# Expert results combined by an adding scatter, in a decoder kernel on one core

## Chip, cores and metric

The kernel runs on 1 core of one Trainium2 chip. The metric is the device time of one execution in microseconds. The runs shown of the kernel before took 854.76, 855.57 and 856.16 us; their median is 855.57.

## The reference

A two-layer decoder over x of shape (8, 256, 256), that is 2048 tokens of 256 values. The change touches its last stage alone, a mixture of 14 experts of which each token uses two:

```python
def _L1_ffn_ref(h, gate_w, w1, b1, w2, b2):
    x = h.reshape(Bb * Ss, Dd)
    probs = jax.nn.softmax(x @ gate_w.T, axis=-1)
    top2_p, top2_i = jax.lax.top_k(probs, 2)
    w = top2_p / jnp.maximum(top2_p.sum(-1, keepdims=True), 1e-10)
    hh = jax.nn.gelu(jnp.einsum('nd,edf->nef', x, w1) + b1, approximate=False)
    all_out = jnp.einsum('nef,efd->ned', hh, w2) + b2
    out0 = all_out[n, top2_i[:, 0]]
    out1 = all_out[n, top2_i[:, 1]]
    moe_out = w[:, 0:1] * out0 + w[:, 1:2] * out1
    return jnp.clip(x + moe_out, -100.0, 100.0).reshape(Bb, Ss, Dd)
x = x + _L1_ffn_ref(_layernorm(x, axis=-1), ...)
```

Each expert is a 256 by 512 and a 512 by 256 matrix with a GELU between them. The stage's input is the normalised x, and it is added once to the two weighted results before the clip.

## The kernel before

Six stages run one after the other; `experts` (from L1881) is the last. x stays in SBUF as 16 tiles of 128 tokens. All engines' programs are written by hand, each in its own order, and meet at semaphores; `over_batches` unrolls a list of phases with lags into a software pipeline.

**Start of the stage.** The eight pairs of token tiles are normalised, turned by TensorE and multiplied by the gate. ScalarE's queue stores the normalised rows to the DRAM tensor `normalised`. SyncE (`sync`, from L1973) loads the two expert weight arrays (in four parts, one of them issued early in the program), then waits until the rows are stored and loads the second bias `b2` over the place where they lay.

**Routing.** VectorE picks the two best experts of each token and gives each of the 4096 choices a place in a list that is grouped by expert, each group padded to whole tiles of 128. The list has `TILES` = 45 tiles. TensorE (L2036) inverts it by a matmul with one-hot arrays: for each place of each tile it gives the token and the weight. The first choice of token n is written as n - 4096 and the second as n - 2048, and an empty place is 0. VectorE adds 4096 (L2221) and has `dest`: n for a first choice, 2048 + n for a second, and 4096, out of bounds, for an empty place. L2222 to L2224 make the weight, the mark of a first choice and the token's number, and release GpSimd and ScalarE (`s_dest`).

**The loop over 45 tiles.** For tile j:

- GpSimd gathers 128 rows of `normalised` by the token numbers (`fetch`, L2270), into a ring of four buffers.
- TensorE turns them (L2048), VectorE copies them to SBUF (L2232) and copies the tile's expert matrix beside them (L2230).
- TensorE makes the hidden layer (L2058), ScalarE applies GELU (L2115), TensorE makes the output (L2068).
- VectorE adds the second bias (L2238), multiplies by the weight and adds the tile's own rows where it is a first choice (L2243). ScalarE has scaled those by the mark (`own_rows`, L2124).
- GpSimd scatters the 128 rows of results to the DRAM tensor `results` of 4096 + 128 rows, by `dest` (`send`, L2279). Rows of a place out of bounds are dropped.

GpSimd's order is fixed: four gathers, and then for each j the gather of tile j + 4 and the scatter of tile j. The result buffer `res` has two halves. VectorE's L2243 for tile j waits until the scatter of tile j - 2 has landed, by one semaphore for even and one for odd tiles (`s_back`). A scatter does not wait for the one before it.

**The tail.** When all scatters have landed, SyncE loads for each of eight batches both choices' rows (16 loads, L1988), GpSimd adds the two (L2290), VectorE clips (L2253) and adds to x (L2255), and SyncE stores the batch (L1997), after it has issued all the loads.

Of the kernel before, what the change touches and what calls it, by code (L numbers as in the profile page):

```python
# [14 lines left out]
F32 = mybir.dt.float32  # L15
# [7 lines left out]
P = 128  # L23
# [14 lines left out]
def wait(eng, sem, value):  # L38

    if not (isinstance(value, int) and value <= 0):  # L40
        eng.wait_ge(sem, value)
# [89 lines left out]
class Core:  # L131
# [15 lines left out]
    def sem(self, name):  # L147

        s = (self.stage_sems or self.ctx).enter_context(self.nc.semaphore(name))
        if self.stage_sems is not None:  # L150
            self.given.append(s)
        return s
# [1728 lines left out]
def experts(c, x, w):  # L1881
# [6 lines left out]
    w2 = c.take([P, E, NFF, D])  # L1888
    w1 = c.take([P, E, NC, FF])
    xd = c.nc.dram_tensor("normalised", (N_TOK, D), F32, kind="Internal").ap()  # L1890
    ys = c.nc.dram_tensor("results", (2 * N_TOK + P, D), F32, kind="Internal").ap()
    work.used = 0
    ln = LayerNorm(c, "moe")

    def place_small():

        early.clear()
        b = Weights()
        b.xn = early.take([P, TT, D])
        b.b2 = b.xn.rearrange("p t d -> p (t d)")[:, 0:E * D].rearrange("p (e d) -> p e d", e=E)  # L1900
        b.gate = early.take([P, NC, GATE_COLS])
        b.b1T = early.take([P, E, NFF])
        b.xnT = early.take([P, 2, NC, S])
        b.own = early.take([P, 2, D])
        b.sum = early.take([P, 2, D])
        b.w1s = early.take([P, 2, NC, FF])
        b.xsT = early.take([P, 2, NC, P])
        at = work.used
        b.hT = work.take([P, 2, NFF, P])
        b.res = work.take([P, 2, D])  # L1910
        end, work.used = work.used, at
        b.where = work.take([P, 2, HALF, 2, TILES])
        assert work.used <= end, (work.used, end)
        work.used = end
        b.dest, b.token = work.take([P, TILES], I32), work.take([P, TILES], I32)
        b.weight, b.is_first = work.take([P, TILES]), work.take([P, TILES])
        b.shift = work.take([P, 2, NT])
        b.at_place = b.w1s.rearrange("p a n f -> p (a n f)").rearrange("p (a t m) -> p a t m", a=2, t=HALF)
        return b
# [35 lines left out]
    s_place, s_where, s_found, s_dest = sem("places"), sem("where"), sem("found"), sem("dest")  # L1955
    s_rows = [sem(f"rows{k}") for k in range(ROWS_RING)]
    s_T, s_xsT, s_w1s, s_h, s_g, s_o, s_res = [sem(n) for n in ("T", "xsT", "w1s", "h", "g", "o", "res")]
    s_back = [sem("back0"), sem("back1")]
    s_own, s_sum, s_both = sem("own_rows"), sem("sum"), sem("both_choices")
    s_load = [sem(f"results_loaded{b}") for b in range(NB)]  # L1960
    s_ch, s_fin = sem("finish_chain"), sem("finished")
    s_exp = sem("expert_table")

    earlier = lambda j, par: j * 8 - 8 * par
    wide = lambda v: v.rearrange("p a b -> p (a b)")
    tw = lambda v: v.unsqueeze(2).broadcast_to([P, TT, E])
    ew = lambda v: v.unsqueeze(1).broadcast_to([P, TT, E])
# [5 lines left out]
    def sync(sp):  # L1973
        sp.wait_ge(s_zero, 1)
        sp.dma_start(b_.gate[:, :, 0:E], c.ins["L1_ffn_gate_wT"].rearrange("(n p) e -> p n e", p=P)).then_inc(s_small, 16)
        sp.dma_start(b_.b1T[:, :, :], c.ins["L1_ffn_b1"].rearrange("p (e f) -> p e f", e=E)).then_inc(s_small, 16)
        sp.dma_start(w1[:, 0:LATE], c.ins["L1_ffn_w1"][0:LATE].rearrange("e (k p) f -> p e k f", p=P)).then_inc(s_w, 16)
        for e0, e1 in ((0, E // 2), (E // 2, E)):
            sp.dma_start(w2[:, e0:e1], c.ins["L1_ffn_w2"][e0:e1].rearrange("e (k p) d -> p e k d", p=P)).then_inc(s_w, 16)
        sp.wait_ge(s_stored, 16 * NB)  # L1980
        sp.dma_start(b_.b2.rearrange("p e d -> p (e d)"),
                     c.ins["L1_ffn_b2"].rearrange("e d -> (e d)").partition_broadcast(P)).then_inc(s_b2, 16)

        sp.wait_ge(s_back[0], 16 * ((TILES + 1) // 2))
        sp.wait_ge(s_back[1], 16 * (TILES // 2))
        for b in range(NB):
            for k in range(2):
                sp.dma_start(back[:, k, b * NT:(b + 1) * NT],  # L1988
                             ys[k * N_TOK + b * S:k * N_TOK + (b + 1) * S].rearrange("(t p) d -> p t d", p=P)).then_inc(s_load[b], 16)
        for b in range(NB):  # L1990
            store(sp, b)

    back = w1.rearrange("p e k f -> p (e k f)")[:, 0:2 * TT * D].rearrange("p (k t d) -> p k t d", k=2, t=TT)

    def store(sp, b):
        sp.wait_ge(s_fin, b + 1)
# [79 lines left out]
    def expert_of(eng, j):  # L2076

        at = bass.ds(j, 1) if not isinstance(j, int) else slice(j, j + 1)
        return eng.value_load(exp_i[0:1, at], min_val=0, max_val=E - 1)
# [48 lines left out]

    def vector(dve):
        dve.memset(b_.gate[:, :, :], 0.0).then_inc(s_zero, 1)  # L2130
        statistics = ln.statistics(dve, x)

        def keep_logits(b, par):
# [85 lines left out]
        dve.wait_ge(s_found, 4)  # L2219
        found = banks[3][:, 0:2 * TILES].rearrange("p (c j) -> p c j", c=2)  # L2220
        link(dve.tensor_scalar(b_.dest[:, :], found[:, 0, :], float(2 * N_TOK), None, ALU.add))  # L2221
        dve.tensor_copy(b_.weight[:, :], found[:, 1, :])  # L2222
        dve.tensor_scalar(b_.is_first[:, :], b_.dest[:, :], N_TOK, None, ALU.is_lt)
        dve.tensor_scalar(b_.token[:, :], b_.dest[:, :], N_TOK - 1, None, ALU.bitwise_and).then_inc(s_dest, 1)  # L2224
        dve.wait_ge(s_exp, 1)
# [8 lines left out]
        def results(j, par):  # L2234
            at = bass.ds(j, 1) if not isinstance(j, int) else slice(j, j + 1)
            e = expert_of(dve, j)
            dve.wait_ge(s_o, j + 1)
            dve.tensor_tensor(b_.sum[:, par].unsqueeze(1), banks[4 + par][:, 0:D].unsqueeze(1), b_.b2[:, bass.ds(e, 1)],  # L2238
                              ALU.add).then_inc(s_sum, 1)
            dve.wait_ge(s_sum, j + 1)  # L2240
            dve.wait_ge(s_own, j + 1)
            wait(dve, s_back[par], earlier(j, par))
            dve.scalar_tensor_tensor(out=b_.res[:, par], in0=b_.sum[:, par], scalar=b_.weight[:, at], in1=b_.own[:, par],  # L2243
                                     op0=ALU.mult, op1=ALU.add).then_inc(s_res, 1)

# [2 lines left out]
        over_batches(dve, [(0, take_rows), (2, results)], depth=4, n=TILES)  # L2248

        for b in range(NB):  # L2250
            dve.wait_ge(s_both, b + 1)
            xb, f = x[:, b * NT:(b + 1) * NT], back[:, 0, b * NT:(b + 1) * NT]
            dve.tensor_scalar(f, f, -100.0, 100.0, ALU.max, ALU.min).then_inc(s_ch, 1)  # L2253
            dve.wait_ge(s_ch, b + 1)
            dve.tensor_tensor(xb, f, xb, ALU.add).then_inc(s_fin, 1)  # L2255

    def gpsimd(pool):
# [18 lines left out]
            fetch(j)  # L2276
        def send(j):
            pool.wait_ge(s_res, j + 1)
            pool.indirect_dma_start(ys, bass.IndirectOffsetOnAxis(ap=b_.dest[:, j:j + 1], axis=0),  # L2279
                                    b_.res[:, j % 2], None, bounds_check=2 * N_TOK - 1, oob_is_err=False).then_inc(s_back[j % 2], 16)  # L2280

        for j in range(TILES):
            if j + ROWS_RING < TILES:
                fetch(j + ROWS_RING)
            send(j)

        for b in range(NB):
            pool.wait_ge(s_load[b], 32)
            f, g = [back[:, k, b * NT:(b + 1) * NT] for k in range(2)]
            pool.tensor_tensor(f, f, g, ALU.add).then_inc(s_both, 1)  # L2290

    return {"norm": ln, "tensor": tensor, "scalar": scalar, "vector": vector, "gpsimd": gpsimd, "sync": sync,
            "early_sync": early_sync}
# [100 lines left out]
```

## Time and profile before

| what | value |
|---|---|
| median of three runs | 855.57 us |
| the profiled execution's own time | 850.73 us |
| its span in the profile | 849.0 us |
| mean granted TensorE clock | 0.904 |
| TensorE busy | 663.8 us, 78% of the span |
| VectorE busy | 493.9 us, 58% |
| ScalarE busy | 346.1 us, 41% |
| GpSimd busy | 271.1 us, 32% |
| 45 gathers on GpSimd | 44.9 us |
| 45 scatters on GpSimd | 59.0 us |

All rows come from the one profiled execution, which was 4.84 us faster than the median of the runs. Differences between instructions are read from its clock, which starts at the span's start. An indirect DMA has two lengths: the time in which GpSimd works on it, and the time from its start until its data have landed, which the views by line give in a line of their own. Engines are PE (TensorE matmuls), PEld (its weight loads), DVE (VectorE), ACT (ScalarE), POOL (GpSimd) and SP (SyncE).

### The profile page before, as it was taken

What the parts mean: (1) busy time and instruction counts of PE and PEld (TensorE: products, weight loads), DVE (VectorE), ACT (ScalarE), POOL (GpSimd) and SP (SyncE); (2) the same over time, 40 slices, a digit from 0 to 9 for tenths busy, and PEclk for the clock granted to TensorE, in tenths of its full rate; (3) what the DMA queues carried; (4) which work ended last, traced back from release to release, by engine and by line L of the source; (5) the groups of instructions that cost most, each with busy time, mean ns of one, the idle gap of its engine ahead of it and who ended that gap; (6) DMA issues with size and microseconds to landing.
All of it is one profiled execution on the core that took longest, in us unless ns stands there. A gap on an engine that the chain in (4) does not pass through costs nothing.

```text
span 849.0 us, 16590 instructions
## 1 busy us (share of the span) xinstructions
PE 663.8 (78%) x4781; PEld 512.4 (60%) x4782; DVE 493.9 (58%) x1664; ACT 346.1 (41%) x844; POOL 271.1 (32%) x331
## 2 busy tenths in 40 slices
PE   4888975688888888699787986662747999999960
PEld 2566653465566655366665654442746999999950
DVE  3688763567766564254676547776473555555536
ACT  1344434155555555355321366762302434434420
POOL 4212212122233212231102103335202566656535
PEclk9999987699999999699998999995556999999995
DMA  9400001322222220600000000001951121212217
GB/s 278 90 1 1 0 1 59 116 68 80 73 79 74 76 86 3 245 4 0 20 25 8 1 1 2 1 2 54 377 203 32 59 64 64 63 60 64 62 44 262
DMA packets 56344, 59.46 MB, mean 70 GB/s; under 512 B 11769, under 2 KB 50110, under 8 KB 56160
## 3 DMA queue, kind: packets, MB, share of 16 engines
q1 hardware_dynamic: 49024, 46.39, 16.9%
q0 software_dynamic: 5088, 10.30, 4.1%
q10 hardware_dynamic: 2176, 2.10, 0.7%
q8 instruction: 26, 0.43, 0.2%
q14 instruction: 30, 0.25, 0.1%
HBM read 36.54 MB, written 10.09 MB: 55 GB/s over the span
## 4 chain that ended last, share of the span: by engine, by line
PE 34%; DVE 9%; issue 8%; POOL 5%; DMA 2%; ACT 1%; POOLq 1%; DVEq 0%; SPq 0%; ACTq 0%
PE bank L2058 9%; PE bank L2068 8%; POOL work L1855 3%; PE bank L1238 2%; DVE work L1778 2%; PE bank L1610 2%; PE bank L2036 2%; PE bank L296 1%; PE bank L1246 1%; PE bank L2013 1%; DMA early<-normalised,work 1%; PE bank L2048 1%; PE bank L1229 1%; POOL work L262 1%; PE bank L1254 1%
## 5 line engine op out<-in xcount | busy, mean ns | idle before, releaser
L262 POOL TENSOR_TENSOR work<-work,minus_half 128x2 f32<-128x2 f32 x42 | 29.7, 708 | 192.1 <-DVE work L231 191.9
L2115 ACT ACTIVATE work<-bank,early 128x128 f32<-128x128 f32 x180 | 51.5, 369 | 95.9 <-PE bank L2058 95.9
L2058 PE MATMUL bank<-early 128*128 128x128 f32 x720 | 89.1, 278 | 0.0
L2068 PE MATMUL bank<-work 128*128 x360 | 85.1, 380 | 0.7 <-ACT work L2115 0.7
L2058 PEld LDWEIGHTS bank<-early 128*128 128x128 f32 x720 | 85.4, 195 | 0.1
L2279 POOL DMA_INDIRECT results<-work x45 | 59.0, 1312 | 56.1 <-DVE work L2243 54.8
L1053 ACT ACTIVATE work<-bank 128x384 f32<-128x384 f32 x128 | 59.8, 492 | 40.7 <-PE bank L953 39.7
L2068 PEld LDWEIGHTS bank<-work 128*128 128x128 f32 x360 | 65.0, 190 | 8.0 <-issue 0.9
L2270 POOL DMA_INDIRECT early<-normalised,work x45 | 44.9, 997 | 59.5 <-DVE work L2224 40.0
L296 PE MATMUL bank<-ident,work 128*128 128x128 f32 x224 | 38.3, 298 | 25.4 <-DVE work L243 7.5
L243 DVE TENSOR_SCALAR work<-x,work 128x256 f32<-128x256 f32 (+1 forms) x84 | 38.6, 502 | 27.9 <-POOL work L262 27.7
L1697 ACT ACTIVATE work<-bank,work 128x256 f32<-128x256 f32 (+1 forms) x128 | 43.3, 423 | 26.7 <-PE bank L1602 26.7
L1119 DVE CUSTOM_DVE_ANT_0 work<-bank,causal 128x256 f32<-128x256 f32 x128 | 53.8, 420 | 0.4 <-issue 0.4
L296 PEld LDWEIGHTS bank<-ident,work 128*128 128x128 f32 x224 | 28.1, 152 | 34.7 <-issue 12.0
L1117 DVE CUSTOM_DVE_ANT_0 work<-bank,causal 128x128 f32<-128x128 f32 x128 | 36.6, 286 | 19.5 <-PE bank L936 18.1
L2230 DVE COPY early<-work 128x1024 f32 x45 | 31.4, 697 | 28.5 <-issue 14.6
L1610 PE MATMUL bank<-work,early 32*128 32x256 f32 (+1 forms) x256 | 30.2, 354 | 22.5 <-DVE work L1778 22.3
L2238 DVE TENSOR_TENSOR early<-bank,early 128x256 f32<-128x256 f32 x45 | 19.1, 425 | 49.0 <-PE bank L2068 49.0
L1855 POOL TENSOR_TENSOR work<-work,minus_half 128x16 f32<-128x16 f32 x8 | 23.3, 2915 | 69.0 <-DVE work L1805 69.0
L1610 PEld LDWEIGHTS bank<-work,early 32*128 32x128 f32 x256 | 22.3, 188 | 32.3 <-DVE work L1778 30.5
L935 PE MATMUL bank<-work 96*128 96x128 bf16 x128 | 29.7, 233 | 15.4 <-DVE work L1119 10.1
L1778 DVE SCALAR_TENSOR_TENSOR work<-bank,work 128x384 f32<-128x384 f32 x64 | 32.7, 552 | 14.4 <-PE bank L1610 14.1
(323 smaller groups left out, 1584.1 us busy)
## 6 DMA issues: line engine op xcount, KB each, us to landing
work<-work SPq DMA_DIRECT2D x208, 64.0 KB, 2.6
work<-in_L_ffn_w SPq DMA_DIRECT2D x2, 3584.0 KB, 30.0
work<-in_L_ffn_w SPq DMA_DIRECT2D x1, 5120.0 KB, 16.5
work<-results SPq DMA_DIRECT2D x16, 256.0 KB, 5.8
early<-in_ctx_T SPq DMA_DIRECT2D x2, 1024.0 KB, 11.2
work<-in_ctx_T SPq DMA_DIRECT2D x8, 256.0 KB, 2.7
work<-in_L_ffn_w SPq DMA_DIRECT2D x1, 2048.0 KB, 11.1
normalised<-early ACTq DMA_DIRECT2D x8, 256.0 KB, 6.4
```

The source lines that it names most:

```text
L296: ins = pe.transpose(bank[:, c * S + t * P:c * S + (t + 1) * P], src[:, t, c * P:(c + 1) * P], ident[:, :])
L1053: act.activation(pt[:, n % PT_RING, :], b_st[n % 3][:, 0:3 * P], ACT.Exp, scale=SCALE).then_inc(s_exp, 1)
L1119: dve.tensor_tensor_reduce(out=junk[:, n % 2, P:3 * P], in0=bank[:, P:3 * P], in1=c.causal[:, P:3 * P], scale=1.0, scalar=NEG, op0=ALU.mul ...
L1610: ins = pe.matmul(b_qk[j][:, t * S:t * S + S - t * P], k, q, start=True, stop=True)
L1697: ins = act.activation(slot[:, cols], bank[:, cols], ACT.Exp, bias=bias)
L1778: dve.scalar_tensor_tensor(out=ct[:, h % CT_RING, :], in0=b_qk[j][:, 0:3 * P], scalar=SCALE, in1=dt[:, h % DT_RING, :], op0=ALU.mult, op1= ...
L1855: pool.tensor_tensor(rr, var, c.minus_half[:, 0:NT * H], ALU.pow).then_inc(s_rr, 1)
L2058: ins = pe.matmul(b_h[par][:, f * P:(f + 1) * P], b_.w1s[:, par, n, f * P:(f + 1) * P], b_.xsT[:, par, n, :], start=(n == 0), stop=(n == N ...
L2068: ins = pe.matmul(b_o[par][:, 0:D], b_.hT[:, par, f, :], w2[:, bass.ds(e, 1), f, :].rearrange("p a d -> p (a d)"), start=(f == 0), stop=(f ...
L2115: ins = act.activation(b_.hT[:, par, f, :], banks[2 + par][:, f * P:(f + 1) * P], ACT.Gelu, bias=b_.b1T[:, bass.ds(e, 1), f])
L2270: pool.indirect_dma_start(b_.rows[:, j % ROWS_RING, :], None, xd, bass.IndirectOffsetOnAxis(ap=b_.token[:, j:j + 1], axis=0)).then_inc(s_r ...
L2279: pool.indirect_dma_start(ys, bass.IndirectOffsetOnAxis(ap=b_.dest[:, j:j + 1], axis=0), b_.res[:, j % 2], None, bounds_check=2 * N_TOK - ...
```

## The change

`results` has one row for each token. It is filled with zeros by a DMA of SyncE, from a buffer that VectorE has cleared. The scatter adds its rows to what is there (`compute_op=ALU.add`), and a new index `row` sends both choices of token n to row n, with 2048 for an empty place; it takes VectorE two more instructions, one of them behind a completed one. As two tiles can add to the same row, each scatter waits for the landing of the one before it. The two semaphores of the landings become one, and VectorE's wait for tile j - 2 goes by it. One array is loaded at the end, in eight loads, each of which VectorE waits for itself, and GpSimd's adds are gone.

```diff
@@ -1888,7 +1888,7 @@
     w2 = c.take([P, E, NFF, D])
     w1 = c.take([P, E, NC, FF])
     xd = c.nc.dram_tensor("normalised", (N_TOK, D), F32, kind="Internal").ap()
-    ys = c.nc.dram_tensor("results", (2 * N_TOK + P, D), F32, kind="Internal").ap()
+    ys = c.nc.dram_tensor("results", (N_TOK, D), F32, kind="Internal").ap()
     work.used = 0
     ln = LayerNorm(c, "moe")
 
@@ -1912,7 +1912,8 @@
         b.where = work.take([P, 2, HALF, 2, TILES])
         assert work.used <= end, (work.used, end)
         work.used = end
-        b.dest, b.token = work.take([P, TILES], I32), work.take([P, TILES], I32)
+        b.dest, b.token, b.row = [work.take([P, TILES], I32) for _ in range(3)]
+        b.back = work.take([P, TILES])
         b.weight, b.is_first = work.take([P, TILES]), work.take([P, TILES])
         b.shift = work.take([P, 2, NT])
         b.at_place = b.w1s.rearrange("p a n f -> p (a n f)").rearrange("p (a t m) -> p a t m", a=2, t=HALF)
@@ -1955,13 +1956,12 @@
     s_place, s_where, s_found, s_dest = sem("places"), sem("where"), sem("found"), sem("dest")
     s_rows = [sem(f"rows{k}") for k in range(ROWS_RING)]
     s_T, s_xsT, s_w1s, s_h, s_g, s_o, s_res = [sem(n) for n in ("T", "xsT", "w1s", "h", "g", "o", "res")]
-    s_back = [sem("back0"), sem("back1")]
-    s_own, s_sum, s_both = sem("own_rows"), sem("sum"), sem("both_choices")
+    s_back, s_blank, s_empty = sem("back"), sem("blank"), sem("results_empty")
+    s_own, s_sum = sem("own_rows"), sem("sum")
     s_load = [sem(f"results_loaded{b}") for b in range(NB)]
     s_ch, s_fin = sem("finish_chain"), sem("finished")
     s_exp = sem("expert_table")
 
-    earlier = lambda j, par: j * 8 - 8 * par
     wide = lambda v: v.rearrange("p a b -> p (a b)")
     tw = lambda v: v.unsqueeze(2).broadcast_to([P, TT, E])
     ew = lambda v: v.unsqueeze(1).broadcast_to([P, TT, E])
@@ -1981,16 +1981,18 @@
         sp.dma_start(b_.b2.rearrange("p e d -> p (e d)"),
                      c.ins["L1_ffn_b2"].rearrange("e d -> (e d)").partition_broadcast(P)).then_inc(s_b2, 16)
 
-        sp.wait_ge(s_back[0], 16 * ((TILES + 1) // 2))
-        sp.wait_ge(s_back[1], 16 * (TILES // 2))
+        sp.wait_ge(s_blank, 1)
+        sp.dma_start(ys.rearrange("(t p) d -> p t d", p=P),
+                     b_.sum[:, 0:1].broadcast_to([P, TT, D])).then_inc(s_empty, 16)
+
+        sp.wait_ge(s_back, 16 * TILES)
         for b in range(NB):
-            for k in range(2):
-                sp.dma_start(back[:, k, b * NT:(b + 1) * NT],
-                             ys[k * N_TOK + b * S:k * N_TOK + (b + 1) * S].rearrange("(t p) d -> p t d", p=P)).then_inc(s_load[b], 16)
+            sp.dma_start(back[:, b * NT:(b + 1) * NT],
+                         ys[b * S:(b + 1) * S].rearrange("(t p) d -> p t d", p=P)).then_inc(s_load[b], 16)
         for b in range(NB):
             store(sp, b)
 
-    back = w1.rearrange("p e k f -> p (e k f)")[:, 0:2 * TT * D].rearrange("p (k t d) -> p k t d", k=2, t=TT)
+    back = w1.rearrange("p e k f -> p (e k f)")[:, 0:TT * D].rearrange("p (t d) -> p t d", t=TT)
 
     def store(sp, b):
         sp.wait_ge(s_fin, b + 1)
@@ -2128,6 +2130,7 @@
 
     def vector(dve):
         dve.memset(b_.gate[:, :, :], 0.0).then_inc(s_zero, 1)
+        dve.memset(b_.sum[:, 0], 0.0).then_inc(s_blank, 1)
         statistics = ln.statistics(dve, x)
 
         def keep_logits(b, par):
@@ -2219,7 +2222,10 @@
         dve.wait_ge(s_found, 4)
         found = banks[3][:, 0:2 * TILES].rearrange("p (c j) -> p c j", c=2)
         link(dve.tensor_scalar(b_.dest[:, :], found[:, 0, :], float(2 * N_TOK), None, ALU.add))
-        dve.tensor_copy(b_.weight[:, :], found[:, 1, :])
+        dve.tensor_scalar(b_.back[:, :], found[:, 0, :], float(-N_TOK), float(-N_TOK), ALU.is_ge, ALU.mult)
+        link(dve.tensor_copy(b_.weight[:, :], found[:, 1, :]))
+        dve.scalar_tensor_tensor(out=b_.row[:, :], in0=found[:, 0, :], scalar=float(2 * N_TOK), in1=b_.back[:, :],
+                                 op0=ALU.add, op1=ALU.add)
         dve.tensor_scalar(b_.is_first[:, :], b_.dest[:, :], N_TOK, None, ALU.is_lt)
         dve.tensor_scalar(b_.token[:, :], b_.dest[:, :], N_TOK - 1, None, ALU.bitwise_and).then_inc(s_dest, 1)
         dve.wait_ge(s_exp, 1)
@@ -2234,12 +2240,13 @@
         def results(j, par):
             at = bass.ds(j, 1) if not isinstance(j, int) else slice(j, j + 1)
             e = expert_of(dve, j)
+            wait_once(dve, j, s_empty, 16)
             dve.wait_ge(s_o, j + 1)
             dve.tensor_tensor(b_.sum[:, par].unsqueeze(1), banks[4 + par][:, 0:D].unsqueeze(1), b_.b2[:, bass.ds(e, 1)],
                               ALU.add).then_inc(s_sum, 1)
             dve.wait_ge(s_sum, j + 1)
             dve.wait_ge(s_own, j + 1)
-            wait(dve, s_back[par], earlier(j, par))
+            wait(dve, s_back, 16 * j - 16)
             dve.scalar_tensor_tensor(out=b_.res[:, par], in0=b_.sum[:, par], scalar=b_.weight[:, at], in1=b_.own[:, par],
                                      op0=ALU.mult, op1=ALU.add).then_inc(s_res, 1)
 
@@ -2248,8 +2255,8 @@
         over_batches(dve, [(0, take_rows), (2, results)], depth=4, n=TILES)
 
         for b in range(NB):
-            dve.wait_ge(s_both, b + 1)
-            xb, f = x[:, b * NT:(b + 1) * NT], back[:, 0, b * NT:(b + 1) * NT]
+            dve.wait_ge(s_load[b], 16)
+            xb, f = x[:, b * NT:(b + 1) * NT], back[:, b * NT:(b + 1) * NT]
             dve.tensor_scalar(f, f, -100.0, 100.0, ALU.max, ALU.min).then_inc(s_ch, 1)
             dve.wait_ge(s_ch, b + 1)
             dve.tensor_tensor(xb, f, xb, ALU.add).then_inc(s_fin, 1)
@@ -2276,18 +2283,16 @@
             fetch(j)
         def send(j):
             pool.wait_ge(s_res, j + 1)
-            pool.indirect_dma_start(ys, bass.IndirectOffsetOnAxis(ap=b_.dest[:, j:j + 1], axis=0),
-                                    b_.res[:, j % 2], None, bounds_check=2 * N_TOK - 1, oob_is_err=False).then_inc(s_back[j % 2], 16)
-
+            wait(pool, s_back, 16 * j)
+            pool.indirect_dma_start(ys, bass.IndirectOffsetOnAxis(ap=b_.row[:, j:j + 1], axis=0),
+                                    b_.res[:, j % 2], None, bounds_check=N_TOK - 1, oob_is_err=False,
+                                    compute_op=ALU.add).then_inc(s_back, 16)
+
+        pool.wait_ge(s_empty, 16)
         for j in range(TILES):
             if j + ROWS_RING < TILES:
                 fetch(j + ROWS_RING)
             send(j)
-
-        for b in range(NB):
-            pool.wait_ge(s_load[b], 32)
-            f, g = [back[:, k, b * NT:(b + 1) * NT] for k in range(2)]
-            pool.tensor_tensor(f, f, g, ALU.add).then_inc(s_both, 1)
 
     return {"norm": ln, "tensor": tensor, "scalar": scalar, "vector": vector, "gpsimd": gpsimd, "sync": sync,
             "early_sync": early_sync}
```

## Rows read from the trace of the kernel before

**Rows 1.** The page: TensorE busy and its clock, 40 equal slices of the span.

```profile
PE   4888975688888888699787986662747999999960
...
PEclk9999987699999999699998999995556999999995
```

**Rows 2.** Stretches: length, busy PE, PEld, DVE, ACT, POOL, clock, DMA share, GB/s.

```profile
643.00:658.00 15.00, 9.66 (x59) 8.85 (x60) 3.90 (x8) 4.26 (x11) 5.74 (x5) 0.72 0.16 45
658.00:822.00 164.00, 162.05 (x1113) 148.72 (x1111) 83.47 (x173) 66.17 (x215) 97.16 (x84) 1.00 0.19 58
822.00:849.00 27.00, 0.00 (x0) 0.00 (x0) 13.59 (x16) 0.00 (x0) 11.92 (x9) 0.57 0.71 233
...
606.00:628.00 22.00, 5.79 (x36) 5.34 (x34) 15.72 (x50) 0.99 (x2) 0.00 (x0) 0.50 1.02 357
628.00:643.00 15.00, 13.94 (x64) 13.73 (x64) 10.04 (x19) 0.00 (x0) 0.00 (x0) 0.50 0.00 0
```

**Rows 3.** Timeline of one tile of the loop: start, us, engine, line, operation.

```profile
692.44 1.53 POOL L2279 DMA_INDIRECT results<-work  x1 [1.22 <-DVE work L2243]
...
694.12 1.95 PE L2058 MATMUL bank<-early 128*128 128x128 f32 x16
...
694.88 0.48 DVE L2243 SCALAR_TENSOR_TENSOR work<-early,work 128x256 f32<-128x256 f32 x1 [0.25 <-DVE early L2238]
...
696.17 1.23 POOL L2279 DMA_INDIRECT results<-work  x1 [0.92 <-DVE work L2243]
...
697.71 0.98 POOL L2270 DMA_INDIRECT early<-normalised,work  x1 [0.30 <-issue]
...
697.85 1.95 PE L2058 MATMUL bank<-early 128*128 128x128 f32 x16
```

**Rows 4.** Timeline of the tail: last scatters, loads, VectorE's work, in part.

```profile
820.34 0.98 POOL L2279 DMA_INDIRECT results<-work  x1 [2.52 <-DVE work L2243]
...
822.07 0.98 POOL L2279 DMA_INDIRECT results<-work  x1 [0.74 <-DVE work L2243]
824.17 8.86 SPq L1988 DMA_DIRECT2D work<-results  x16
...
828.85 0.43 DVE L2253 TENSOR_SCALAR work<-work 128x512 f32<-128x512 f32 x1 [7.56 <-POOL work L2290]
...
843.62 0.69 DVE L2255 TENSOR_TENSOR x<-work,x 128x512 f32<-128x512 f32 x1
...
844.68 0.69 DVE L2255 TENSOR_TENSOR x<-work,x 128x512 f32<-128x512 f32 x1
```

**Rows 5.** Instructions of the scatter's line, 2279: durations, then landings.

```profile
L2279 POOL DMA_INDIRECT results<-work x45: 985/1236/1536, 659.0 to 822.1; - x45
...
DMA to landing us min/median/max: 2.1/2.7/3.0
```

**Rows 6.** The same of the gather's line, 2270.

```profile
L2270 POOL DMA_INDIRECT early<-normalised,work x45: 943/978/1572, 643.6 to 807.3; - x45
...
DMA to landing us min/median/max: 2.7/2.8/3.9
```

**Rows 7.** Short stretches around one scatter and one gather (columns as in rows 2).

```profile
693.10:694.20 1.10, 1.10 (x8) 0.95 (x7) 0.32 (x1) 1.00 (x4) 0.87 (x1) 1.00 0.00 0
694.20:694.85 0.65, 0.65 (x8) 0.65 (x8) 0.42 (x1) 0.00 (x0) 0.57 (x1) 1.00 0.23 78
694.85:695.60 0.75, 0.75 (x9) 0.75 (x9) 0.48 (x1) 0.00 (x0) 0.41 (x1) 1.00 0.00 0
695.60:696.50 0.90, 0.90 (x8) 0.85 (x7) 0.68 (x2) 0.21 (x1) 0.33 (x1) 1.00 0.48 141
```

**Rows 8.** Landings of the loads of line 1988.

```profile
DMA to landing us min/median/max: 2.6/5.8/7.1
```

**Rows 9.** Timeline of the routing's end: release of the first gather.

```profile
642.10 0.20 DVE L2221 TENSOR_SCALAR work<-bank 128x45 int32<-128x45 f32 x1 [2.43 <-PE bank L2036]
...
643.61 1.57 POOL L2270 DMA_INDIRECT early<-normalised,work  x1 [39.97 <-DVE work L2224]
```

## The prediction

> **What bounds the kernel now.** I read the page's slices first [rows 1]: the loop and the tail that this change touches lie in the last quarter of the span, where TensorE has eight full slices and then an empty one. The table of stretches [rows 2] cuts that part by what goes on in it. From 658 to 822 us, the loop over 45 tiles of rows, TensorE works 162.05 of 164 us at a granted clock of 1.00; from 822 to 849 us it does nothing. So the loop is bound by TensorE, and the tail by something else. The timeline of one tile [rows 3] gives the loop's period: hidden-layer matmuls start at 694.12 and again at 697.85, so 3.73 us. In that period the GpSimd queue issues one scatter (696.17) and one gather (697.71) and mostly waits for VectorE's result. The reader should see that 3.73 us is what every chain through the scatter has to fit into.
>
> The tail is a chain of transfers and small work [rows 4]: the last scatter starts at 822.07, its landing releases SyncE at 824.17, 16 loads are issued in 8.86 us, GpSimd adds the two choices, VectorE clips and adds to x, and the span ends 3.63 us after VectorE's last add (845.37 to 849.0).
>
> **Part 1, the new wait.** Send j now waits until scatter j-1 has landed. Its queue is GpSimd's: behind the waiting send stands the gather of tile j+5, and VectorE's second result instruction waits for scatter j-2, as it did before. So consider the chain scatter to scatter. Its first piece is the landing, counted from the start of the instruction: 2.1 / 2.7 / 3.0 us (least, median, most) for the plain scatter [rows 5]. Its second is from release to start: VectorE's result ends at 694.88 + 0.48 = 695.36 and the scatter starts at 696.17, 0.81 us later [rows 3]; a wait for a landing is assumed to cost the same, 0.8 us. Together 3.5 us for a plain scatter: only 0.23 us below the period. The gather that stands between two sends (0.98 us) is issued while the scatter flies, and costs this chain nothing. Everything therefore hangs on x, by how much an adding scatter lands later than a plain one.
>
> No row shows an adding transfer, so x is bounded. Below: 0, if the destination's old values are read beside the source; a gain has no reason. Above: 2.8 us, a whole gather (median landing [rows 6]) ahead of each write, since adding means fetching 128 rows from memory first. The value I take comes from the pieces nearest to it. Around one scatter and one gather [rows 7], the 16 DMA engines are busy 0.48 of 0.90 us for the gather (0.43 us each) and 0.23 of 0.65 us for the scatter (0.15 us): an added read costs about 0.43 us if the write waits for it. And the list of addresses grows: a row has two sides now (0.98 us of GpSimd for 128 rows, without disturbance [rows 6]) and three then, half as much again, an estimate of 0.49 us. So x = 0.43 + 0.49, say 0.9 us, and the chain's period is 3.5 + 0.9 = 4.4 us. It passes TensorE's 3.73 us from x = 0.23 on.
>
> One more look at those rows. The scatter starts at 692.44 [rows 3]; the DMA engines, done with an earlier gather at 693.10, idle until 694.20, and what the scatter moves is over by 694.85 [rows 7]: some 1.8 of 2.4 us pass ahead of the first byte. The Trainium skill, page "DMA: Bandwidth & Descriptors", section "Anatomy of one DMA — SWDGE (gpsimd) path", puts most of its 2 us behind the last byte, in the write's receipt, and calls descriptor generation small. By that rule the 0.49 us would fall away, and the sum would be about +2 us; by the rows, where most time goes ahead of the transfer, it stands.
>
> The sum of this part. The first send moves from 659.0 [rows 5] to 659.4 us (part 3). The last starts 44 periods later and lands after 2.7 + x: 659.4 + 44(3.5 + x) + 2.7 + x = 816.1 + 45x, against 824.17 now [rows 4]. That is 45x - 8.0: with x = 0.9, +32.5 us. TensorE then idles some 0.7 us in each tile.
>
> What else could be late: a chain over three periods, from a send over the gather behind it to the result three tiles on. Scatter 1.24 us [rows 5], gap 0.31, landing of the gather 2.8, TensorE's work of one tile at most 3.73, bias sum under 0.5 with its gap of 0.25, result 0.48 and 0.81 to the send [rows 3, 5, 6]: 10.1 us, and three present periods are 11.2. At 4.4 us there is room for it even with 0.49 us more; at 3.73 us it would be nearly late itself.
>
> **Part 2, the tail.** Loads fall from 16 to 8, and the eight GpSimd adds go. The first load lands at best 2.6 us after its issue [rows 8], so VectorE starts 2.6 us after SyncE's release rather than 828.85 - 824.17 = 4.7 us. It then needs 1.06 us a batch where nothing disturbs it (843.62 to 844.68 [rows 4]); the load of a batch needs less (262 KB at the 357 GB/s of a full stretch [rows 2], 0.73 us), so VectorE sets the pace: 8.6 us with a little slack. Now it needs 845.37 - 828.85 = 16.5 us, as it follows the GpSimd adds and twice as many loads. With 3.6 us for the last store the tail is 2.6 + 8.6 + 3.6 = 14.8 us against 24.8. Stores and loads now overlap more, so I give back half a microsecond: -9.5 us. Its ends: -2.1 us, if VectorE only starts earlier and keeps its old pace, and -10.0 without what I give back.
>
> **Part 3, the routing end and the zero fill.** VectorE gets two small instructions and one more link ahead of the release of the first gather: 0.20 us each, like the one at 642.10 [rows 9]: +0.4 us, all on the path, since GpSimd has waited 39.97 us for it. The memset of 256 columns lies at the stage's start, under 0.2 us, beside TensorE's turns. SyncE issues the fill of 2.1 MB behind its load of the second bias. The engines of the DMA are full until about 628 and idle from there to 643 [rows 2]: at the 357 GB/s of that stretch the fill takes 5.9 us and ends near 634, some 25 us ahead of the first send. The idle stretch is what hides it; without it 5.9 us would stand ahead of the gathers. Its wait on GpSimd and on VectorE is passed at once. The product that finds whether 16 j - 16 has come in replaces one of the same form: nothing.
>
> **The sum.** 45x - 8.0 - 9.5 = 45x - 17.5 (the 0.4 us is in it), so +23.0 us with x = 0.9, and no change at x = 0.39. The profiled execution took 850.73 us (span 849.0 and 1.73 around it) and would become 873.7. The median of the runs shown is 855.57, 4.84 above it; the same +23.0 on that gives **878.6 us**.
>
> **Rivals.** *The addition rides free (other side).* If x stays under 0.23 us, TensorE still sets the loop, and the waiting only stretches the last sends, of which the last now follows after 1.73 us (820.34, 822.07 [rows 4]) and would follow after 3.5: last landing at 820.34 + 0.4 + 3.5 + x + 2.7 + x = 826.9 + 2x, +2.8 us. With the tail that is -6.7 us, 848.9 us. It decides at x = 0.39. For it speaks how short the transfer is (0.15 us of engine time), and that reads of both sides can run side by side; against it, that the margin is 0.23 us and the landing's own spread 0.9. By the Trainium skill, "HBM Reference", section "Latency", an access takes 0.2 us on average; an accumulation that costs one such access would land on this rival, at -6.3 us. No row here prices such an access. Chance 0.28, of which 0.04 lies within 0.2%.
>
> *Adding is a slow path.* If rows are read, added and written one after another on each DMA engine, x lies between 1.6 and 2.8 us: at 2.2 the sum is +81.5, 937 us. For it: each engine has eight rows, and nothing in the trace shows them overlap with a read in between. Against it: plain rows cost little each. Chance 0.13.
>
> *The clock.* With gaps in every tile TensorE might lose its clock: it had 0.50 through 15 us in which it was busy for 13.94, after a stretch of 5.79 in 22, and 0.72 at 9.66 of 15 [rows 2]. At half the clock a tile would take 7.46 us, and the sum 45 x (7.46 - 3.5) - 17.5 = +161 us. But at 3.73 of 4.4 us it is 85% busy, and the page's slices of seven and eight tenths mostly hold 9 [rows 1]. Chance 0.03.
>
> **Numbers.** Forecast (x from 0.43 to 1.6) 0.56; the likeliest value is its own, 878.6. About 0.2% (1.7 us) is what can be told from no change, x from 0.35 to 0.43. Faster 0.24, same 0.04, slower 0.72. The range runs from 848, just under the first rival's time, to x = 1.6, +54.5 us or 910; beyond it lie the other two rivals. The forecast case alone spans 857 to 910.
>
> **What would show it.** Right: in the loop, sends 4.4 us apart and released by the landing before them, GpSimd waiting for "DMA results"; the scatter's landing at 3.6 us and its GpSimd time near 1.5; TensorE busy 85% of the loop at a clock near 1.00; sum from VectorE earlier than its send; the tail 15 us, VectorE's batches 1.06 us apart. Wrong: sends still 3.73 us apart (x small); landing beyond 4.3 us; a clock below 0.9 in the loop; a tail above 20 us; first send later than 660 us.

## The result, and the profile after

The changed kernel takes 880.11 us in the median of four runs (878.56 to 881.76), against 855.25 us for the kernel before; the ratio is 1.029, with a 95% interval of 1.0267 to 1.0313. That is +24.8 us where +23.0 was forecast. The execution profiled here took 878.56 us, its span is 876.7 us.

The table of stretches, with the columns of [rows 2]:

```profile
658.00:859.00 201.00, 172.02 (x1128) 150.42 (x1126) 85.17 (x174) 66.39 (x216) 116.33 (x86) 0.99 0.29 48
859.00:877.00 18.00, 0.00 (x0) 0.00 (x0) 8.33 (x16) 0.00 (x0) 1.41 (x1) 0.50 0.71 233
```

Against [rows 2], the loop has grown from 164 to 201 us, and TensorE, which filled it, is now busy for 172.02 of 201 us, 86%, at a granted clock of 0.99. The stretch of the tail has shrunk, from 27 to 18 us.

The lines of the scatter, answering to [rows 5] (durations in ns; what released it, us and times; landing from its start in us):

```profile
L2287 POOL DMA_INDIRECT results<-work x45: 1552/1584/2004, 660.7 to 858.9; - x45
...
  DMA results<-work: 39.8, 25
  ACT early L2126: 30.7, 19
  DVE work L2250: 2.1, 1
...
DMA to landing us min/median/max: 2.7/3.7/4.4
```

An adding scatter lands after 3.7 us in the median, where a plain one took 2.7; GpSimd works on it for 1.58 us instead of 1.24. In 25 of 45 cases the profile names the landing of the scatter before as what released it. The other 19 it puts on ScalarE's copy (L2126), because a wait for several things goes to the one that came last by the records; the timeline of one such piece, in part, shows that this can't be meant:

```profile
702.67 1.58 POOL L2287 DMA_INDIRECT results<-work  x1 [0.87 <-DMA results<-work]
...
703.97 0.48 DVE L2250 SCALAR_TENSOR_TENSOR work<-early,work 128x256 f32<-128x256 f32 x1 [0.25 <-DVE early L2245]
704.56 1.16 POOL L2277 DMA_INDIRECT early<-normalised,work  x1 [0.30 <-issue]
...
707.14 1.58 POOL L2287 DMA_INDIRECT results<-work  x1 [1.42 <-DMA results<-work]
...
711.78 1.58 POOL L2287 DMA_INDIRECT results<-work  x1 [1.77 <-ACT early L2126]
```

VectorE's result for the send at 707.14 is ready at 703.97 + 0.48 = 704.45, 2.7 us early. What comes just before 707.14 is the landing of the scatter of 702.67, some 3.7 us after its start. The gather at 704.56 is issued meanwhile. The chain that ended last, in order of time, says the same where it runs from scatter to scatter (start, us, what):

```profile
734.03 3.75 DMA results<-work
...
737.89 0.53 issue
...
738.43 0.19 issue
738.63 3.74 DMA results<-work
```

3.75 us of flight, and 0.85 us from the landing to the next start, of which 0.53 and 0.19 are issue: from 734.03 to 738.63 it is 4.60 us. By each scatter's own landing in the trace, 42 of the 44 later sends start 0.81 to 0.88 us after the landing of the one before. Over the whole loop, the first send is at 660.72 and the last at 858.86: 198.14 us for 44 periods, 4.50 us each. Before they were 3.71 us.

The tail, in the lines that answer to [rows 4]:

```profile
858.86 1.55 POOL L2287 DMA_INDIRECT results<-work  x1 [1.94 <-DMA results<-work]
861.60 3.94 SPq L1990 DMA_DIRECT2D work<-results  x8
864.30 0.43 DVE L2260 TENSOR_SCALAR work<-work 128x512 f32<-128x512 f32 x1 [8.80 <-DMA work<-results]
...
871.15 0.69 DVE L2262 TENSOR_TENSOR x<-work,x 128x512 f32<-128x512 f32 x1
...
872.21 0.69 DVE L2262 TENSOR_TENSOR x<-work,x 128x512 f32<-128x512 f32 x1
```

The first load reaches VectorE 2.70 us after SyncE's release, the batches follow 1.06 us apart, and the end comes 876.7 - 861.60 = 15.1 us after the release. It was 24.8 us.

The routing's end, as [rows 9], and the start of the stage on VectorE in both kernels (the kernel before first):

```profile
643.72 0.21 DVE L2224 TENSOR_SCALAR work<-bank 128x45 int32<-128x45 f32 x1 [2.43 <-PE bank L2038]
...
645.58 1.57 POOL L2277 DMA_INDIRECT early<-normalised,work  x1 [40.31 <-DVE work L2230]
```

```profile
587.50 0.09 DVE L2130 MEMSET early<- 128x32 f32 x1 [0.17 <-DVEq L2332]
```

```profile
589.13 0.09 DVE L2132 MEMSET early<- 128x32 f32 x1 [0.17 <-DVEq L2337]
```

This stage starts 1.63 us later, before any line that the change touches. In the profiled executions below it starts anywhere from 587.5 to 596.1 us, so this is no part of the change. The 27.7 us between the two spans are therefore 1.6 of earlier stages, 0.1 up to the first send, 35.7 of the loop (200.88 us from first send to last landing, against 165.14), less 9.7 in the tail. The change itself is thus worth 26.1 us in these two executions. The two lie 4.5 us (before) and 1.6 us (after) under the medians of their kernels, which is why the medians differ by 24.8 us and the spans by 27.7.

### The profile page after: what moved, and what is told of

It is laid out like the page before. It is cut to its first block, busy times and chain, and to the rows that moved or that the text cites. A ratio compares the mean times of both kernels' runs of the same rounds, so it can differ in the third digit from the quotient of the medians.

```text
span 876.7 us, 16622 instructions
## 1 busy us (share of the span) xinstructions
PE 675.2 (77%) x4781; PEld 514.3 (59%) x4782; DVE 490.0 (56%) x1667; ACT 345.9 (39%) x844; POOL 278.4 (32%) x323
## 4 chain that ended last, share of the span: by engine, by line
PE 20%; DMA 14%; issue 11%; DVE 8%; POOL 5%; ACT 2%; POOLq 1%; ACTq 1%; DVEq 0%
DMA results<-work 11%; DMA early<-normalised,work 3%; PE bank L2060 3%; POOL work L1855 2%; PE bank L1610 2%; PE bank L1238 2%; DVE work L1778 2%; PE bank L2038 2%; POOL results L2287 1%; PE bank L296 1%; PE bank L1246 1%; PE bank L2015 1%; PE bank L1229 1%; POOL work L262 1%; PE bank L2070 1%
## 5 line engine op out<-in xcount | busy, mean ns | idle before, releaser
L2287 POOL DMA_INDIRECT results<-work x45 | 72.6, 1614 | 72.5 <-DMA results<-work 39.8
L2060 PE MATMUL bank<-early 128*128 128x128 f32 x720 | 91.3, 282 | 0.0
L2277 POOL DMA_INDIRECT early<-normalised,work x45 | 49.8, 1107 | 60.2 <-DVE work L2230 40.3
L1610 PE MATMUL bank<-work,early 32*128 32x256 f32 (+1 forms) x256 | 32.7, 377 | 21.5 <-DVE work L1778 21.3
L2050 PE MATMUL bank<-ident,early 128*128 128x128 f32 x90 | 19.6, 301 | 30.2 <-DMA early<-normalised,work 30.0
## 6 DMA issues: line engine op xcount, KB each, us to landing
results<-early SPq DMA_DIRECT2D x1, 2048.0 KB, 15.7
```

Of the source, the lines that this page charges most:

```text
L1610: ins = pe.matmul(b_qk[j][:, t * S:t * S + S - t * P], k, q, start=True, stop=True)
L2060: ins = pe.matmul(b_h[par][:, f * P:(f + 1) * P], b_.w1s[:, par, n, f * P:(f + 1) * P], b_.xsT[:, par, n, :], start=(n == 0), stop=(n == N ...
L2277: pool.indirect_dma_start(b_.rows[:, j % ROWS_RING, :], None, xd, bass.IndirectOffsetOnAxis(ap=b_.token[:, j:j + 1], axis=0)).then_inc(s_r ...
```

## The experiments

Each is compared with the kernel before on the same chip; microseconds are the ratio times the kernel before (853.3 to 854.6 us).

### The wait alone

```diff
-    s_back = [sem("back0"), sem("back1")]
+    s_back = sem("back")
...
         def send(j):
             pool.wait_ge(s_res, j + 1)
+            wait(pool, s_back, 16 * j)
```

> The kernel before with one edit: each plain scatter waits for the landing of the one before it. Two arrays, 16 loads and GpSimd's adds stay. Theory: a plain scatter lands 2.7 us after its start and 0.8 us pass to the next start, 3.5 us in all, under TensorE's 3.73 us; so the loop keeps its period of 3.73 us and only the last sends are stretched: about +2.4 us, 857.7 us. Rival, the wait itself is what costs (it also holds back the gather behind it, which the loop needs): sends more than 4.2 us apart and over +20 us.

855.45 us, ratio 1.0013 (0.9996 to 1.0031): +1.1 us, not to be told from nothing. The scatter's line (what released it, landing):

```profile
  DMA results<-work: 9.0, 8
...
DMA to landing us min/median/max: 2.1/2.7/3.0
```

From the first send (667.94) to the last (831.91) a period is 3.73 us. The wait is there, and costs almost nothing as long as the scatter is plain: the profile puts only 8 sends down to it, and the 9.0 us for which GpSimd idled before them lay beside TensorE's work, which nothing interrupted for want of rows.

### The addition alone

```diff
+        for k in range(2):
+            sp.dma_start(ys[k * N_TOK:(k + 1) * N_TOK].rearrange("(t p) d -> p t d", p=P),
+                         b_.sum[:, 0:1].broadcast_to([P, TT, D])).then_inc(s_empty, 16)
...
-                                    b_.res[:, j % 2], None, bounds_check=2 * N_TOK - 1, oob_is_err=False).then_inc(s_back[j % 2], 16)
+                                    b_.res[:, j % 2], None, bounds_check=2 * N_TOK - 1, oob_is_err=False,
+                                    compute_op=ALU.add).then_inc(s_back[j % 2], 16)
```

> The kernel before with the other half: the scatters add into two zeroed arrays, each row is written once, and no scatter waits for the one before it. 16 loads and GpSimd's adds stay; the zero fill has 4.2 MB. Theory: adding makes a scatter land at 3.7 us in place of 2.7, but nobody waits for the landing of the scatter just before, so the loop keeps 3.73 us: +0.5 to +2 us, about 856.5 us. Rival, adding is a load on the DMA engines or on GpSimd that slows the loop whatever waits there are: +20 us or more.

858.13 us, ratio 1.0047 (1.0029 to 1.0065): +4.0 us. More than expected, far less than the rival. The landing is later here too, and no send waits for the one just before it; but a period is 3.82 us (659.38 to 827.47), so something else has come over 3.73. The scatter's line, and in part the timelines of GpSimd and VectorE:

```profile
L2287 POOL DMA_INDIRECT results<-work x45: 1552/1806/2103, 659.4 to 827.5; - x45
...
  issue: 14.7, 26
...
DMA to landing us min/median/max: 2.7/3.9/4.4
```

```profile
717.08 2.09 POOL L2287 DMA_INDIRECT results<-work  x1 [0.64 <-issue]
...
719.48 0.98 POOL L2278 DMA_INDIRECT early<-normalised,work  x1 [0.30 <-issue]
...
719.53 0.48 DVE L2251 SCALAR_TENSOR_TENSOR work<-early,work 128x256 f32<-128x256 f32 x1 [0.25 <-DVE early L2246]
...
720.82 1.87 POOL L2287 DMA_INDIRECT results<-work  x1 [0.35 <-issue]
```

The profile writes "issue" before 26 of the 45 scatters, because nothing arrived in the short gap in front of them. That does not make GpSimd's queue the limit: VectorE's result is ready at 719.53 + 0.48 = 720.01, while GpSimd is still at the gather, and the send starts 0.81 us later, as in the kernel before. 41 of the 45 sends start 0.76 to 0.86 us after their result, and 23 of the 44 intervals between sends are 3.73 or 3.74 us, TensorE's period. Longer ones hold the loss. Ahead of some of them TensorE waits for gathered rows (its line among the waits from 658 to 830 us: us in total, times, longest; the kernel before has no such wait), and the chain that ended last reaches one of them by a scatter and the gather behind it:

```profile
PE bank L2054 <- DMA early<-normalised,work: 3.1, 6, 0.8
```

```profile
717.08 2.09 POOL results L2287
719.17 0.30 issue
719.48 3.42 DMA early<-normalised,work
...
723.02 0.43 PE bank L2054 x2
```

The longer scatter puts the gather behind it off: that one starts 2.40 us after its scatter here, and after 1.54 or 1.84 us in the kernel before. Gathers that land late (up to 3.9 us, in both kernels) then come too late for TensorE. The six waits are 3.1 us of the 4.0; what the rest is stays open.

### A plain scatter into the one array

```diff
-                                    b_.res[:, j % 2], None, bounds_check=N_TOK - 1, oob_is_err=False,
-                                    compute_op=ALU.add).then_inc(s_back, 16)
+                                    b_.res[:, j % 2], None, bounds_check=N_TOK - 1, oob_is_err=False).then_inc(s_back, 16)
```

> The changed kernel without the addition: a plain scatter into the one array, still one under way at a time, so that of a token's two choices the later row remains and the other's share is left out. Theory: landing 2.7 us, sends 3.73 us apart as TensorE allows, and the shorter tail: 0.4 + 2.4 - 9.5 = -6.7 us, about 848.6 us. Rival, the wait costs the loop: slower than 860 us.

846.14 us, ratio 0.9904 (0.9872 to 0.9936): -8.2 us. All of the change but the addition makes the kernel faster: the wait, the zero fill, the extra routing instructions and the short tail are in it. Its loop has a period of 3.74 us (662.15 to 826.76) and a tail of 844.6 - 828.83 = 15.8 us. The whole loss of the change hangs on `compute_op`. The kernel leaves out the share of whichever of a token's two choices is written first.

### No rows moved

```diff
-        dve.scalar_tensor_tensor(out=b_.row[:, :], in0=found[:, 0, :], scalar=float(2 * N_TOK), in1=b_.back[:, :],
+        dve.scalar_tensor_tensor(out=b_.row[:, :], in0=found[:, 0, :], scalar=float(4 * N_TOK), in1=b_.back[:, :],
```

> The changed kernel with every row number out of bounds: the adding scatters are issued and waited for, but move no rows, and the experts' share is left out of the output. It splits the 1.0 us by which the adding scatter lands later: GpSimd's longer list of addresses (1.58 us against 1.24, or 0.98 undisturbed) and the transfer. Theory, 0.6 us is the list and 0.4 us or more the rows: landing 2.7 to 2.9 us, period at or under 3.73 us, about 849 us. Rival, the gather that is issued behind each scatter delays its landing: landing stays near 3.7 us and the time near 880 us.

853.73 us, ratio 0.9995 (0.9976 to 1.0014), where 849 was expected. The scatter's line and GpSimd's timeline:

```profile
L2287 POOL DMA_INDIRECT results<-work x45: 1552/1805/2102, 660.8 to 832.6; - x45
...
  issue: 24.4, 32
...
DMA to landing us min/median/max: 2.7/3.0/3.3
```

```profile
715.38 1.58 POOL L2287 DMA_INDIRECT results<-work  x1 [0.73 <-issue]
717.27 0.98 POOL L2277 DMA_INDIRECT early<-normalised,work  x1 [0.31 <-issue]
718.99 1.84 POOL L2287 DMA_INDIRECT results<-work  x1 [0.74 <-issue]
```

The landing falls to 3.0 us, so the gather behind a scatter does not hold it up, and the rival is out: the rows account for 0.7 of 3.7 us in the medians, and for more where GpSimd's own time is the same. The split is cleaner from the end of GpSimd's work to the landing. In the medians over the 41 tiles ahead of the last four, which are empty in every run, that is 1.44 us for a plain scatter (kernel before), 2.15 us for an adding one (changed kernel) and 1.17 us for an adding one without rows (here). GpSimd's own time is 1.24, 1.58 and 1.81 us. So of x, some 0.35 us is GpSimd's and 0.7 us is the moving of rows in both directions. Undisturbed, the list alone would make more of a difference: GpSimd's shortest times are 985 and 1552 ns, and the shortest landings, in the last four tiles, 2.1 us plain [rows 5] and 2.7 us adding. In the loop, at 1.24 us in the median, the plain scatter mostly takes longer than its shortest time already.

That the time is not 849 us has two reasons. A period is 3.90 us. The profile writes "issue" before 32 of the scatters, but by their own landings 34 of the 44 later sends start 0.85 us after the landing of the one before: the scatter of 715.38 lands at 718.14, just before the gather behind it is done at 718.25, and the next starts at 718.99. At a landing of 3.0 us the chain from scatter to scatter takes 3.85 us and still lies over TensorE's 3.73. And TensorE waits for gathered rows, as in the last experiment (the same line, from 658 to 830 us):

```profile
PE bank L2050 <- DMA early<-normalised,work: 4.7, 8, 0.8
```

The gap of 0.73 us is no price of waiting for two semaphores: `fetch` waits for two as well and its gap is 0.30 us.

### GpSimd's queue made longer

```diff
                                     b_.res[:, j % 2], None, bounds_check=2 * N_TOK - 1, oob_is_err=False).then_inc(s_back[j % 2], 16)
+            wait(pool, s_pad, j)
+            pool.tensor_tensor(wide(one2), wide(L), wide(L), ALU.add).then_inc(s_pad, 1)
```

> The kernel before with one added GpSimd instruction behind each scatter, an addition over 128x224 on idle buffers, some 0.6 us: plain scatters, no wait among them, no longer landing. It asks whether GpSimd's own queue is what slowed the kernel that only adds (+4.0 us), where a scatter took GpSimd 1.81 us and no landing was waited for. Theory: yes; scatter 1.24 to 1.53, the addition 0.6 and a gap, gather 0.98, and gaps of 0.3 and 0.7 to 0.8 come to 3.9 to 4.1 us, over TensorE's 3.73: sends 3.9 us apart and +4 to +12 us. Rival: the queue has room and the +4.0 us came from the DMA side: sends 3.73 us apart, under +1.5 us.

856.48 us, ratio 1.0034 (1.0015 to 1.0052): +2.9 us. The period is 3.77 us (660.75 to 826.61), less than the theory's 3.9.

```profile
705.67 1.24 POOL L2279 DMA_INDIRECT results<-work  x1 [0.46 <-issue]
706.91 0.59 POOL L2282 TENSOR_TENSOR early<-early 128x224 f32<-128x224 f32 x1
707.66 0.99 POOL L2270 DMA_INDIRECT early<-normalised,work  x1 [0.16 <-issue]
```

The addition takes 0.60 us, but the gap behind it shrinks to 0.16 us, so it puts the gather off by 0.45 us, less than its own time. Neither side of the expectation came out: the period is close to the rival's 3.73 us, and +2.9 us lies between the two costs, with an interval (from +1.3 us) that reaches the rival's 1.5. The trace says how it costs time: not by a full queue at every send, but by TensorE's waits for rows (from 658 to 830 us).

```profile
PE bank L2048 <- DMA early<-normalised,work: 1.9, 6, 0.5
```

So work on GpSimd that puts the gather off is enough for this loss, without any adding scatter. The interval overlaps with that of the +4.0 us of the addition alone; whether the DMA side has a share there can't be told.

### The wait only where the expert changes

The edit in part; VectorE works out `due_i`, and the landings are counted by two semaphores again.

```diff
+        def due_of(j):
+            if j < 3:
+                return 16 * ((j + 1) // 2)
+            return pool.value_load(due_i[0:1, j:j + 1], min_val=16, max_val=16 * TILES)
+
-        def send(j):
+        def send(j, due):
             pool.wait_ge(s_res, j + 1)
-            wait(pool, s_back, 16 * j)
+            if j:
+                pool.wait_ge(s_back[(j - 1) % 2], due)
```

> The changed kernel, but a scatter waits for the one before it only where the expert changes: two tiles of one expert never hold the same token. Of the 44 waits 13 remain (14 experts), their values worked out on VectorE and loaded into a register by GpSimd for each tile; the landings are counted by two semaphores again. Theory, the two costs are separate: without a wait the period is GpSimd's own, 3.8 to 3.9 us as in the kernel that only adds, and a border costs up to 0.7 us more: 4.0 us on average, 3.7 us less than 0.5 x 44 = 22 us saved, about 861 us. If the register loads cost GpSimd nothing and the loop's slack takes up the borders, 852 us. Rival, the period is set by something other than the wait for the landing (contention between adding scatters and gathers on the DMA engines): sends stay 4.5 us apart and the time near 880 us.

855.09 us, ratio 1.001 (0.9988 to 1.0033): 24 us of the loss are gone, with every scatter still adding. The landing is about the same:

```profile
L2302 POOL DMA_INDIRECT results<-work x45: 1552/1585/2102, 662.2 to 836.3; - x45
...
  DMA results<-work: 21.4, 14
...
DMA to landing us min/median/max: 2.7/3.8/4.3
```

14 scatters wait for a landing, with GpSimd idle for 1.5 us each, and a period is 3.96 us (662.21 to 836.28). The scatters land no sooner with most of the waits gone, so it is the wait that makes their 3.8 us count. Not all of the loop's time comes back: TensorE waits for gathered rows 11 times, for 8.6 us. The time lies between the two figures given for this theory, whose share for GpSimd's own period does not stand, as the two experiments above show. The Trainium skill, page "DMA: Bandwidth & Descriptors", section "Rules for kernel authors", says that with an accumulating DMA beside another access of the same bytes a write that lands in between is lost, so that one must wait for the earlier one's semaphore. That is why the wait can be left out only between tiles of one expert; what happens without it no run here shows.

### VectorE adds the two choices

```diff
-            dve.wait_ge(s_both, b + 1)
+            dve.wait_ge(s_load[b], 32)
...
+            dve.tensor_tensor(f, f, g, ALU.add).then_inc(s_ch, 1)
...
-        for b in range(NB):
-            pool.wait_ge(s_load[b], 32)
-            f, g = [back[:, k, b * NT:(b + 1) * NT] for k in range(2)]
-            pool.tensor_tensor(f, f, g, ALU.add).then_inc(s_both, 1)
```

> The kernel before with the tail alone changed: VectorE adds the two choices itself, GpSimd's eight adds are gone, the 16 loads of 4.2 MB stay. It splits the 9.7 us that the tail gained. Theory, the bytes matter: 4.2 MB of loads and 2.1 MB of stores at some 350 GB/s are 18 us, and VectorE needs 1.75 us a batch, 14 us behind a first load at 3.4 us; tail 21 to 22 us in place of 24.8, about 852 us. Rival, the GpSimd adds were all of it: tail near 17 us, 847 us.

849.54 us, ratio 0.996 (0.9937 to 0.9983): -3.4 us. It is faster than both kernels. Its tail:

```profile
824.97 9.07 SPq L1988 DMA_DIRECT2D work<-results  x16
828.55 0.69 DVE L2253 TENSOR_TENSOR work<-work 128x512 f32<-128x512 f32 x1 [6.45 <-DMA work<-results]
...
843.66 0.69 DVE L2257 TENSOR_TENSOR x<-work,x 128x512 f32<-128x512 f32 x1
```

From 824.97 to 846.9 it is 21.9 us, as the theory had it. So of the 9.7 us that the changed kernel gains in its tail, 2.9 come from GpSimd's adds and 6.8 from the halved loads, which also end VectorE's own third instruction.

## Why the prediction held, and the step that missed

**The chain from scatter to scatter** is what bounds the loop, as forecast. Landing 3.7 + 0.85 us = 4.55 us where the tiles are full, and 3.5 to 3.6 us between the last four, empty ones, 4.50 on average, against 3.6 + 0.8 = 4.4. The sum rule 45x - 8.0 gives +37.0 us with x = 1.0, and the trace has 861.60 - 824.17 = 37.4, of which 1.6 us are the later start of the stage. So the whole sum, 45x - 17.5, would be +27.5 us with the x that was measured, and the two profiled executions have +26.1. That the medians' +24.8 lies so close to the forecast's +23.0 is in part luck.

**x** was taken as 0.9 (0.49 list, 0.43 transfer) and is 1.0 to 1.1, with the shares the other way round: some 0.35 us more of GpSimd's time and 0.7 us more behind it. This is the step that missed, and its two errors partly cancel. The transfer was priced by the engine time of a gather (0.43 us); from GpSimd's end to the landing it grew from 1.44 to 2.15 us. The list was priced undisturbed, where it does add 0.57 us (0.49 was estimated), but the plain scatter in the loop took 1.24 us and not 0.98, so that less was added to it. By the Trainium skill, page "DMA: Bandwidth & Descriptors", section "Anatomy of one DMA — SWDGE (gpsimd) path", generation is small and most of the fixed time lies behind the last byte. The trace does not agree. In the last, empty scatter of the changed kernel (stretches with the columns of [rows 2]) 2.1 of 2.7 us pass before the DMA engines do anything:

```profile
858.80:860.40 1.60, 0.00 (x0) 0.00 (x0) 0.00 (x0) 0.00 (x0) 1.54 (x1) 0.50 0.00 0
860.40:861.00 0.60, 0.00 (x0) 0.00 (x0) 0.00 (x0) 0.00 (x0) 0.01 (x1) 0.50 0.00 0
861.00:861.20 0.20, 0.00 (x0) 0.00 (x0) 0.00 (x0) 0.00 (x0) 0.00 (x0) 0.50 0.33 5
```

The +2 us would have missed by 23. By the Trainium skill, page "HBM Reference", section "Latency", an access takes 0.2 us on average. An addition that costs one such access, -6.3 us in the prediction's sum, would have missed by 31.

**The rival "the addition rides free"** needed x under 0.23 us, and x is 1.0. It also let TensorE set the period undisturbed up to there, which a GpSimd that works longer on each scatter does not allow.

**The chain over three periods** was summed at 10.1 us of 11.2, with the remark that at 3.73 us another 0.49 us would make it nearly late. The addition alone shows that chain: scatter, gather behind it, TensorE's turns. With 0.57 us more for the scatter in the median, and landings of the gather of 3.4 us and more where the sum had 2.8, it is late now and then, for 3.1 us in all. The prediction took the median landing there and not its spread. At 4.5 us a period this did not set the time, as it had said.

**The tail** was forecast at -9.5 us and is -9.7: 2.70 + 7 x 1.06 + one batch + the last store. VectorE sets the pace there, as said.

**The zero fill** is hidden: its one issue (L1985) starts 620.6 us into the span and lands 15.7 us later, at 636.3, 24 us ahead of the first send. It was put near 634.

**The routing's end** was put at +0.4 us on the path. From VectorE's first instruction of it to the gather it is 1.86 us, against 1.51 [rows 9]: +0.35. From the stage's start to the first send, though, the two kernels differ by 0.1 us (71.59 and 71.53), so it hardly shows in the end.

**The clock** stayed at 0.99 with TensorE 86% busy, so that rival is out, and the slow path (x from 1.6) as well.

The parts taken alone do not add up: the wait costs 1.1 us, the addition 4.0, and the tail gives back 9.7, which would be a faster kernel; together they are 25 us slower. The wait alone makes a chain of 3.5 us, which fits under 3.73; the addition alone makes a landing later for which the next send does not wait. Only together do they make a chain of 4.5 us.

## What to carry to other kernels

A wait for the landing of the previous transfer is free as long as the landing and the way from release to start stay below the loop's period, and costs the whole excess in every round from there on; so price the wait with the transfer that will be waited for, not with the one in today's trace. When an instruction on the issuing engine becomes longer, follow what stands behind it in that queue too: here the gather came later, and TensorE waited for the ones that also landed late. Where the profile says "issue", compare the start with the landings and results before it, as a wait can end while the engine is still at other work. When a gain sits in the tail, look for the part of it that needs nothing from the loop: here moving one addition to another engine gave 3.4 us.

## What the runs showed of the hardware

An indirect scatter of 128 rows of 1 KB that adds in memory took GpSimd 1.55 us undisturbed, against 0.98 us for a plain one, and landed after 3.7 us instead of 2.7. From the end of GpSimd's work to the landing it is 2.15 us against 1.44, and 1.17 us without any row to move. Between two of GpSimd's DMA instructions 0.30 us pass when what the second waits for came long before, also with two semaphores. From VectorE's result to the send it is 0.80 us, and from the landing of the scatter before 0.85 us (42 of 44 sends of the changed kernel), and no less in the run without rows, where GpSimd is still at a gather when the landing comes. GpSimd's time for an adding scatter grew to 2.1 us in some cases; which work on another engine disturbs it was not tested.
